# First stage of a two-layer network: router logits by one product per batch against a strip of zeros, and the zeros of the combine buffer stored one block later

## The chip, the cores and the metric

One core of a Trainium2 chip runs the whole program. The metric is the device time of one execution in microseconds (us). Three runs of the kernel before are given, and one more that was profiled.

## The reference, cut to what matters

The input is 8 batches of 512 tokens with 256 features. Layer 0 normalises them, runs a mixer and a mixture of 16 experts in which each expert picks its 64 best tokens of a batch, and layer 1 is attention and a second mixture. The change touches only the start of layer 0:

```
xn = _layernorm(x)                                   # (8, 512, 256)
...
router_logits = silu(xn @ router_w1) @ router_w2     # (8, 512, 16), hidden width 128
expert_probs = softmax(router_logits.transpose(0, 2, 1), axis=-1)    # over the 512 tokens
expert_weights, token_indices = top_k(expert_probs, 64)
...
zeros((512, 256)).at[token_indices].add(expert_out * expert_weights)
```

So the choice of tokens needs logits with one (batch, expert) pair per row, 8 x 16 = 128 rows, and 512 tokens along each row. The expert outputs are added into a buffer `f0` that has to be zero first. The mixer needs, per token, the factor `1 / sqrt(var * rstd^2 + eps)`, called `r2` in the kernel, and its square and negative.

## The kernel before, in words

The program is a row of blocks. In a block each engine has its own list of instructions, engines meet only at semaphores, and all engines meet at the block's end. A block's first instructions follow when the last engine of the block ahead is done. The blocks that matter here are `constants`, `layer0_norm`, `choose_tokens` and `layer0_mix_and_experts`, in this order. A batch is four tiles of 128 tokens, so a batch of x is 128 partitions x 4 x 256 numbers, 512 KB.

`layer0_norm` goes through the 8 batches:

- SP (the queue of the sync engine) loads x of a batch (line 206), stores the normalised batch (line 217), and loads weights (lines 210 to 212, 218). In its list the load of batch n+2 stands ahead of a wait for the normalised batch n and its store. A load also waits until the load two batches earlier has landed. At the end of the list stand eight stores of zeros into `f0`, 512 KB each (line 220). The tile `k.pad`, set in `constants`, is their source.
- VectorE takes statistics of batch n+1 (lines 307, 311, 313), normalises batch n (line 321), and copies the logits of batch n-3 out of PSUM (line 326).
- GpSimd raises `veps` of a batch to the power -0.5, 4 columns (line 281, `rstd`). After the eighth batch it works out `r2`, `r2sq` and `r2neg` for all 32 columns at once in six instructions (lines 286 to 296), one of them again a power (line 293).
- TensorE transposes batch n+1 (line 233, 8 instructions), multiplies batch n by `rw1` (line 241, `hidden`; the profile shows its two products as 4 passes of 512 columns), and multiplies batch n-1 by `rw2` (line 249, `logits`: four products with 16 columns each, in the profile 8 passes).
- ScalarE copies the transposed batch out of PSUM (line 267, two instructions) and then applies Silu to the hidden values (line 272), batch by batch.

`choose_tokens` turns the logits with four transposes (line 131) so that each of the 128 rows is a (batch, expert) pair, takes the row's negated maximum (line 151), the exponential (line 140, its function table is loaded first) and then eight rounds of picking eight maxima (lines 160 to 163).

`layer0_mix_and_experts` begins with loads by SP: the mixer weight (line 398), `w2` and `w3` of expert 0, and, when the first tile is free again, `w1` of expert 0 (line 396), then one store of zeros (line 401), and later the loads for expert 1 (line 396) and the filling of another buffer (line 416). GpSimd gathers tokens of experts 0 and 1 (line 644), waits for the eight zero stores of the block before (`m.zeroed`), and goes on with the mixer's factors (line 613). ScalarE and VectorE split the weights in two parts (lines 580, 746, 552, 728). TensorE starts with the mixer's projection (line 425); its second group needs a VectorE copy (lines 678, 679) that stands behind the splitting of the weights in VectorE's list.

Of the kernel before, what the change touches and what calls it, by code (L numbers as in the profile page):

```python
# [13 lines left out]
P = 128  # L14
# [93 lines left out]
def choose_tokens(nc, R, k):  # L108
# [11 lines left out]
    B = R.banks(3)  # L120
    row0_done, lgT, exp_done, listed, listedT, own_sem, nm = [sem(n) for n in ("row0_done", "lgT", "exp_done", "listed", "listedT", "dve", "nm")]
    with nc.Block() as block:
# [5 lines left out]
        @block.tensor  # L128
        def _(pe):
            for t in range(T):  # L130
                ins = nc.tensor.transpose(B[0][:, t * P:(t + 1) * P], k.logits[:, t].rearrange("p b e -> p (b e)"), k.ident[:])
            ins.then_inc(lgT, 1)
            pe.wait_ge(listed, 1)
            nc.tensor.transpose(B[1][:, 0:P], rows[:].rearrange("p a c -> p (a c)"), k.ident[:])
            nc.tensor.transpose(B[2][:, 0:P], share[:].rearrange("p a c -> p (a c)"), k.ident[:]).then_inc(listedT, 1)

        @block.scalar
        def _(act):
            act.wait_ge(nm, 1)
            nc.scalar.activation(ex[:], B[0][:], ACT.Exp, bias=neg_max[:], accum_out=total[:]).then_inc(exp_done, 1)  # L140

        @block.vector
        def _(dve):
# [6 lines left out]
            dve.wait_ge(lgT, 1)  # L150
            nc.vector.tensor_reduce(neg_max[:], B[0][:], AX.X, ALU.max, negate=True).then_inc(nm, 1)
# [26 lines left out]
            for par in range(2):  # L178
                half = slice(par * CAP, (par + 1) * CAP)
                for dst, bank in ((k.slot_row, B[1]), (k.slot_share, B[2])):  # L180
                    src = bank[half, 0:P].rearrange("p (t i e) -> p i e t", i=2, e=E0)[:, par]
                    own.step(nc.vector.tensor_copy(dst[half], src))
# [4 lines left out]
def layer0_norm(nc, R, k, m, x_b, xn_b, f_b, w):  # L187

    sb, sem = R.sb, R.sem
    rw1, rw2 = sb("rw1", [P, DC, RH]), sb("rw2", [P, E0])  # L190
# [7 lines left out]
    xT_ps, xT_sb, h_ps, h_sb, lg_ps, lg_sb, r_done = [sem(n) for n in ("xT_ps", "xT_sb", "h_ps", "h_sb", "lg_ps", "lg_sb", "r_done")]  # L198

    with nc.Block() as block:  # L200

        @block.sync
        def _(sp):
# [21 lines left out]
        def _(pe):  # L225
# [37 lines left out]
        def _(act):  # L263
            for n in range(NB):
# [7 lines left out]
                nc.scalar.activation(hT[:, n % 2, :], B[4 + n % 2][:], ACT.Silu).then_inc(h_sb, 1)  # L272

        @block.gpsimd
        def _(pool):
            own = Steps(pool, r_done, 7, 0)
            own.step(nc.gpsimd.memset(m.half[:], -0.5))
            own.wait()
# [4 lines left out]
            flat_rstd = rstd[:].rearrange("p b t -> p (b t)")  # L283
            flat_var = mv[:, :, :, 1].rearrange("p b t -> p (b t)")
            pool.wait_ge(rstd_done, NB)
            own.step(nc.gpsimd.tensor_tensor(small[:, 0, :], flat_rstd, flat_rstd, ALU.mult))
            own.wait()
            own.step(nc.gpsimd.tensor_tensor(small[:, 1, :], small[:, 0, :], flat_var, ALU.mult))
            own.wait()
            land(pool, k)  # L290
            own.step(nc.gpsimd.tensor_scalar(small[:, 2, :], small[:, 1, :], RMS_EPS, None, ALU.add))
            own.wait()
            own.step(nc.gpsimd.tensor_tensor(m.r2[:], small[:, 2, :], m.half[:], ALU.pow))
            own.wait()
            own.step(nc.gpsimd.tensor_tensor(m.r2sq[:], m.r2[:], m.r2[:], ALU.mult))
            own.step(nc.gpsimd.tensor_scalar(m.r2neg[:], m.r2[:], -1.0, None, ALU.mult))
            own.wait()
            own.end()

        @block.vector  # L300
        def _(dve):
# [22 lines left out]
            def logits(n):  # L324
                dve.wait_ge(lg_ps, n + 1)
                nc.vector.tensor_copy(k.logits[:, :, n, :], B[6 + n % 2][:, 0:T * E0].rearrange("p (t e) -> p t e", e=E0)).then_inc(lg_sb, 1)

            statistics(0)
            for n in range(NB):
# [3 lines left out]
                if n >= 3:  # L333
                    logits(n - 3)
            for n in range(NB - 3, NB):
                logits(n)
            dve.wait_ge(lg_sb, NB)


def layer0_mix_and_experts(nc, R, k, m, xn_rows, xn_b, f_rows, xs_g, none_rows, wsw_d, w1_d, w2_d, w3_d):  # L340
# [46 lines left out]
    with nc.Block() as block:  # L387

        @block.sync
        def _(sp):  # L390
# [1622 lines left out]
```

## Time and profile before

| what | value |
|---|---|
| three runs | 1783.84, 1784.66, 1787.1 us (median 1784.66) |
| profiled execution | 1782.32 us |
| its span, first to last instruction | 1780.6 us |
| TensorE busy | 1573.8 us, 88% of the span |
| VectorE, ScalarE, GpSimd busy | 1171.3, 922.1, 729.9 us |
| mean granted TensorE clock | 0.938 of full speed |

Times are microseconds from the span's start, and a matmul's end is modelled. In a timeline row the first number is the start, the second the time the group took, then engine, line, operation, written tile and read tiles, shapes and the count; the bracket is the idle time of the engine before it and what ended that. PE is TensorE, PEld its weight loads, DVE VectorE, ACT ScalarE, POOL GpSimd, SPq the DMA queue of SP. "PEclk" is the granted TensorE clock as a share of full speed (1.00 is 2.4 GHz, 0.50 is 1.2 GHz).

### The profile page before, as it was taken

To read this page: it belongs to the slowest core of one execution; us is meant where nothing else is said; L and a number is where in the kernel's file an instruction comes from. 1 tells how busy PE (TensorE), PEld (TensorE's weight loads), DVE (VectorE), ACT (ScalarE), POOL (GpSimd) and SP (SyncE) were. 2 spreads that over 40 slices of the span, in tenths; PEclk is the share of its full clock that TensorE was granted. 3 is DMA by queue.
4 is the path that set the end of the run, shared out by engine and by line. 5 is a ranking of instruction groups with operands and counts; after the bars stand their busy time and mean duration, and the time that the engine had idled before them with its cause. 6 is when DMAs were issued, how large, how long until landed. Compare 5 with 4: busy or idle time off the path is not lost.

```text
span 1780.6 us, 27053 instructions
## 1 busy us (share of the span) xinstructions
PE 1573.8 (88%) x9562; PEld 1141.8 (64%) x9562; DVE 1171.3 (66%) x1851; ACT 922.1 (52%) x1428; POOL 729.9 (41%) x661
## 2 busy tenths in 40 slices
PE   6269999999999829963899999999999999999975
PEld 4147787777777716641677777777777777777631
DVE  6536756756765536647666666777777777777647
ACT  2134554454454322310455556767776767676645
POOL 4213533443353254412233323455555555555410
PEclk9689999999999958985899999999999999999976
DMA  6423644644433167953334244666666666767464
GB/s 228 165 83 95 150 111 100 173 89 114 106 74 104 16 191 267 323 196 113 106 99 122 94 137 127 187 165 180 171 179 177 178 179 170 187 165 192 109 186 152
DMA packets 218919, 265.39 MB, mean 149 GB/s; under 512 B 19616, under 2 KB 160416, under 8 KB 218784
## 3 DMA queue, kind: packets, MB, share of 16 engines
q1 hardware_dynamic: 191904, 227.92, 42.2%
q0 software_dynamic: 26880, 35.73, 11.2%
q8 instruction: 77, 1.26, 0.3%
q14 instruction: 58, 0.48, 0.1%
HBM read 174.30 MB, written 88.75 MB: 148 GB/s over the span
## 4 chain that ended last, share of the span: by engine, by line
PE 38%; SPq 4%; DVE 4%; DMA 2%; ACT 1%; issue 1%; POOL 0%; DVEq 0%; ACTq 0%
PE a_hidden_bank L93 15%; PE a_bank L93 8%; PE a_bank L1519 5%; PE a_max_bank L1488 5%; PE a_score_bank L1509 3%; DMA a_ka<-qk 2%; SPq L1311 2%; SPq L1315 1%; PE a_max_bank L1534 1%; DVE a_neg_max L1784 1%; PE a_bank L1526 1%; DVE a_w20lo L1825 1%; ACT a_xThi L1667 1%; DVE a_hT1lo L1815 0%; SPq L1377 0%
## 5 line engine op out<-in xcount | busy, mean ns | idle before, releaser
L1645 ACT ACTIVATE a_prob<-a_score_bank 128x1024 f32<-128x1024 f32 x240 | 246.2, 1026 | 254.5 <-PE a_score_bank L1509 218.7
L1784 DVE TENSOR_REDUCE a_neg_max<-a_max_bank 128x2 f32<-128x1024 f32 x249 | 304.1, 1221 | 90.7 <-PE a_max_bank L1488 90.4
L1441 POOL DMA_INDIRECT fs<-a_y,a_token x80 | 127.1, 1589 | 188.9 <-ACT a_y L1693 165.1
L1488 PE MATMUL a_max_bank<-a_ka,a_qa 48*128 48x512 f32 x498 | 127.7, 509 | 23.2 <-DVE a_neg_max L1784 13.1
L1519 PE MATMUL a_bank<-a_prob,a_va 128*32 128x512 f32 x1024 | 145.8, 643 | 0.8 <-ACT a_prob L1645 0.6
L1807 DVE SCALAR_TENSOR_TENSOR a_tg<-a_tg,a_hidden_bank 128x512 f32<-128x512 f32 x112 | 76.8, 686 | 83.2 <-ACT a_tg L1655 83.2
L651 POOL DMA_INDIRECT f<-e_ye,c_slot_row x64 | 100.9, 1577 | 74.2 <-issue 50.5
L1509 PE MATMUL a_score_bank<-a_qa,a_ka 50*128 50x512 f32 x480 | 100.7, 415 | 5.4 <-DMA a_qa<-a_ml 3.0
L425 PE MATMUL e_bank<-m_wqkv,x_rows 128*128 128x512 f32 (+1 forms) x256 | 92.4, 506 | 14.7 <-DVE e_qkv L679 13.3
L739 DVE TENSOR_TENSOR e_h<-e_bank,e_sge 128x512 f32<-128x512 f32 x64 | 44.3, 692 | 85.8 <-ACT e_sge L563 85.3
L1488 PEld LDWEIGHTS a_max_bank<-a_ka,a_qa 48*128 48x128 f32 x498 | 47.9, 189 | 70.0 <-DVE a_neg_max L1784 27.6
L93 PE MATMUL a_hidden_bank<-a_xThi,a_w31hi 128*128 128x256 f32 x288 | 89.8, 312 | 0.0
L1655 ACT ACTIVATE a_tg<-a_hidden_bank 128x512 f32<-128x512 f32 x112 | 67.2, 600 | 41.9 <-PE a_hidden_bank L93 41.4
L644 POOL DMA_INDIRECT e_xg<-xn,c_slot_row x64 | 70.8, 1106 | 43.7 <-issue 43.7
L93 PE MATMUL e_bank<-e_w3hi,e_heThi 128*128 128x256 f32 x256 | 81.1, 317 | 7.8 <-DVE e_heTlo L743 7.8
L1811 DVE TENSOR_TENSOR a_h<-a_hidden_bank,a_tg 128x512 f32<-128x512 f32 x112 | 77.5, 692 | 13.0 <-PE a_hidden_bank L93 1.2
L93 PE MATMUL a_hidden_bank<-a_xThi,a_w11hi 128*128 128x256 f32 x288 | 85.0, 295 | 0.0
L93 PE MATMUL a_hidden_bank<-a_xThi,a_w31lo 128*128 128x256 f32 x288 | 82.5, 287 | 0.0
L93 PE MATMUL a_hidden_bank<-a_xTlo,a_w31hi 128*128 128x256 f32 x288 | 82.5, 286 | 0.0
L425 PEld LDWEIGHTS e_bank<-m_wqkv,x_rows 128*128 128x128 f32 x256 | 49.0, 197 | 52.1 <-issue 34.5
L93 PE MATMUL a_hidden_bank<-a_xTlo,a_w11hi 128*128 128x256 f32 x288 | 81.9, 284 | 0.0
L93 PE MATMUL a_hidden_bank<-a_xThi,a_w11lo 128*128 128x256 f32 x288 | 81.7, 284 | 0.0
(350 smaller groups left out, 4772.9 us busy)
## 6 DMA issues: line engine op xcount, KB each, us to landing
a_raw<-in_W SPq DMA_DIRECT2D x120, 512.0 KB, 4.9
e_raw<-in_w SPq DMA_DIRECT2D x48, 512.0 KB, 4.4
a_qa<-qk SPq DMA_DIRECT2D x192, 64.0 KB, 3.7
a_ka<-qk SPq DMA_DIRECT2D x192, 64.0 KB, 3.2
xs<-c_pad SPq DMA_DIRECT2D x20, 516.0 KB, 8.5
a_xg<-xs SPq DMA_DIRECT2D x20, 516.0 KB, 4.7
qk<-p_hi SPq DMA_DIRECT2D x32, 256.0 KB, 5.7
qk<-p_lo SPq DMA_DIRECT2D x32, 256.0 KB, 5.5
```

The costliest lines, as they stand in the source:

```text
L93: ins = nc.tensor.matmul(out, a[i][x], b[l][y], start=first and n == m == 0, stop=last and n == len(pairs) - 1 and m == 2)
L425: ins = nc.tensor.matmul(bank[:, 0:f1 - f0], m.xnT[:, n, ch, t * P:(t + 1) * P], m.wqkv[:, ch, f0:f1], start=ch == 0, stop=ch == DC - 1)
L644: nc.gpsimd.indirect_dma_start(xg[u][:, t, :], None, xn_rows, bass.IndirectOffsetOnAxis(k.slot_row[:, e, t:t + 1], 0)).then_inc(xg_in[u], 16)
L651: nc.gpsimd.indirect_dma_start(f_rows, bass.IndirectOffsetOnAxis(k.slot_row[:, e, t:t + 1], 0), ye[:, t, :], None, compute_op=ALU.add).the ...
L1441: nc.gpsimd.indirect_dma_start(f_rows, bass.IndirectOffsetOnAxis(token[x % 4][:, t:t + 1], 0), y[:, t, :], None, compute_op=ALU.add).then_ ...
L1488: nc.tensor.matmul(max_bank(g, m)[:, s, :], qa[q][rows, p, t * P:(t + 1) * P], ka[q][rows, p, :], start=True, stop=True).then_inc(p1_ps, 1)
L1509: nc.tensor.matmul(score_bank(g, u)[:, s, :], ka[q][rows, p, j * P:(j + 1) * P], qa[q][rows, p, :], start=True, stop=True).then_inc(s_ps, 1)
L1519: ins = nc.tensor.matmul(OB[rows, :], va[g % NR][:, j, rows], prob[j % 2][:, h_, :], start=j == 0, stop=j == T - 1, tile_position=(0, 32 * ...
L1645: nc.scalar.activation(prob[j % 2][:, 2 * p:2 * p + 2, :], score_bank(g, u)[:], ACT.Exp, scale=float(D) ** -0.5).then_inc(p_done, 1)
L1784: nc.vector.tensor_reduce(neg_max[:, g % 2, :, T * p + t], max_bank(g, m)[:], AX.X, ALU.max, negate=True).then_inc(mx_done, 1)
L1807: nc.vector.scalar_tensor_tensor(tg[:], tg[:], 1.0, GATE[:], ALU.add, ALU.mult).then_inc(act_done, 1)
L1811: nc.vector.tensor_tensor(h[:], VALUE[:], tg[:], ALU.mult).then_inc(h_done, 1)
```

## The change

In `layer0_norm` `rw2` becomes a strip of 240 columns: GpSimd writes zeros into all of it, SP waits for that (`half_set`) and loads the 16 weight columns into its columns 112 to 127. The logits of batch n are one product of 128 columns of this strip with the hidden values, so that only rows 16n to 16n+15 of the result are not zero. All eight products add up in one PSUM bank, which is then the transposed matrix that the choice needs. ScalarE copies it to `k.logits` once, at the end; VectorE's eight copies and `choose_tokens`' four transposes go. The loads of x run two batches further ahead, the loads of `wqkv` and `wout` stand behind the store of batch 3, `r2` and its companions are worked out batch by batch, 4 columns at a time, and the eight stores of zeros into `f0` move to `layer0_mix_and_experts`, behind the load of `w1` of expert 0.

```diff
 choose_tokens:
-            for t in range(T):
-                ins = nc.tensor.transpose(B[0][:, t * P:(t + 1) * P], k.logits[:, t].rearrange("p b e -> p (b e)"), k.ident[:])
-            ins.then_inc(lgT, 1)
...
-            nc.scalar.activation(ex[:], B[0][:], ACT.Exp, bias=neg_max[:], accum_out=total[:]).then_inc(exp_done, 1)
+            nc.scalar.activation(ex[:], k.logits[:], ACT.Exp, bias=neg_max[:], accum_out=total[:]).then_inc(exp_done, 1)
...
-            dve.wait_ge(lgT, 1)
-            nc.vector.tensor_reduce(neg_max[:], B[0][:], AX.X, ALU.max, negate=True).then_inc(nm, 1)
+            nc.vector.tensor_reduce(neg_max[:], k.logits[:], AX.X, ALU.max, negate=True).then_inc(nm, 1)

 layer0_norm, SP:
-            sp.dma_start(rw2[:], w["rw2"]).then_inc(r_in, 16)
-            sp.dma_start(m.wqkv[:], w["wqkv"]).then_inc(m.w_in, 16)
+            sp.wait_ge(half_set, 2)
+            sp.dma_start(rw2[:, P - E0:P], w["rw2"]).then_inc(r_in, 16)
+            load_x(2)
+            load_x(3)
             for n in range(NB):
-                if n + 2 < NB:
-                    load_x(n + 2)
+                if n + 4 < NB:
+                    load_x(n + 4)
                 sp.wait_ge(xn_done, n + 1)
                 sp.dma_start(at(xn_b, n), xn[n % 2][:]).then_inc(xn_out[n % 2], 16)
-            sp.dma_start(m.wout[:], w["wout"]).then_inc(m.w_in, 16)
-            for c in range(NB):
-                sp.dma_start(at(f_b, c), k.pad[:, :, 0:D]).then_inc(m.zeroed, 16)
+                if n == 3:
+                    sp.dma_start(m.wqkv[:], w["wqkv"]).then_inc(m.w_in, 16)
+                    sp.dma_start(m.wout[:], w["wout"]).then_inc(m.w_in, 16)

 layer0_norm, TensorE, logits(n):
-                if n >= 2:
-                    pe.wait_ge(lg_sb, n - 1)
-                for t in range(T):
-                    ins = nc.tensor.matmul(B[6 + n % 2][:, t * E0:(t + 1) * E0], hT[:, n % 2, t * P:(t + 1) * P], rw2[:], start=True, stop=True)
-                ins.then_inc(lg_ps, 1)
+                first = (NB - 1 - n) * E0
+                nc.tensor.matmul(B[6][:], rw2[:, first:first + P], hT[:, n % 2, :], start=n == 0, stop=n == NB - 1).then_inc(lg_ps, 1)

 layer0_norm, ScalarE, at the end of its list:
+            act.wait_ge(lg_ps, NB)
+            nc.scalar.activation(k.logits[:], B[6][:], ACT.Copy).then_inc(lg_sb, 1)
+            act.wait_ge(lg_sb, 1)

 layer0_norm, GpSimd:
+            first.step(nc.gpsimd.memset(rw2[:], 0.0))
...
             for n in range(NB):
+                own = Steps(pool, r_done, 6, n)
+                now = slice(n * T, (n + 1) * T)
                 pool.wait_ge(veps_done, n + 1)
                 nc.gpsimd.tensor_tensor(rstd[:, n, :], veps[:, n, :], m.half[:, 0:T], ALU.pow).then_inc(rstd_done, 1)
-            pool.wait_ge(rstd_done, NB)
-            own.step(nc.gpsimd.tensor_tensor(small[:, 0, :], flat_rstd, flat_rstd, ALU.mult))
+                pool.wait_ge(rstd_done, n + 1)
+                own.step(nc.gpsimd.tensor_tensor(small[:, 0, now], flat_rstd[:, now], flat_rstd[:, now], ALU.mult))
...
+                own.step(nc.gpsimd.tensor_tensor(m.r2[:, now], small[:, 2, now], m.half[:, now], ALU.pow))
...

 layer0_norm, VectorE:
-            def logits(n):
-                dve.wait_ge(lg_ps, n + 1)
-                nc.vector.tensor_copy(k.logits[:, :, n, :], B[6 + n % 2][:, 0:T * E0].rearrange("p (t e) -> p t e", e=E0)).then_inc(lg_sb, 1)
...
 layer0_mix_and_experts, SP:
             for i in (1, 2, 0):
                 load(i, 0)
+            for c in range(NB):
+                sp.dma_start(at(f_b, c), k.pad[:, :, 0:D]).then_inc(m.zeroed, 16)
             sp.dma_start(none_rows, k.pad[:, :, 0:D]).then_inc(filled, 16)
```

The six `r2` instructions of a batch, with the waits between them, stand in GpSimd's list behind that batch's `rstd` and ahead of the next batch's.

## Rows read from the trace of the kernel before

**Rows 1.** The stretches of the program: busy time of each engine, granted clock, DMA

```profile
0.00:51.00 51.00, 32.03 (x160) 22.18 (x160) 27.52 (x112) 15.28 (x26) 19.25 (x26) 1.00 0.73 244
...
200.00:300.00 100.00, 97.00 (x461) 72.95 (x459) 65.12 (x94) 47.54 (x96) 37.77 (x33) 1.00 0.49 122
```

**Rows 2.** Timeline of SP's queue in the first block

```profile
13.48 0.51 SPq L206 DMA_DIRECT2D n_x<-in_x  x1
...
40.76 9.81 SPq L220 DMA_DIRECT2D f<-c_pad  x8
```

**Rows 3.** Timeline of VectorE in the first block, last batch

```profile
34.83 1.41 DVE L307 BATCH_NORM_STATS2 n_stats<-n_x 128x6 f32<-128x256 f32 x4 [1.06 <-DMA n_x<-in_x]
...
38.37 1.41 DVE L321 TENSOR_SCALAR n_xn<-n_x,n_mv,n_rstd 128x256 f32<-128x256 f32 x4
```

**Rows 4.** Timeline of TensorE, ScalarE and VectorE towards the first block's end

```profile
26.15 1.98 PE L241 MATMUL n_bank<-x_rows,n_rw 128*128 128x512 f32 x4
...
41.70 0.94 PEld L233 LDWEIGHTS n_bank<-c_ident,n_xn 128*128 128x128 f32 x8
...
42.83 1.98 PE L241 MATMUL n_bank<-x_rows,n_rw 128*128 128x512 f32 x4
...
44.85 0.60 ACT L272 ACTIVATE n_hT<-n_bank 128x512 f32<-128x512 f32 x1 [2.07 <-PE n_bank L241]
...
45.34 1.08 ACT L267 ACTIVATE x_rows<-n_bank 128x512 f32<-128x512 f32 x2
...
46.48 1.98 PE L241 MATMUL n_bank<-x_rows,n_rw 128*128 128x512 f32 x4 [0.87 <-ACT x_rows L267]
...
48.30 1.91 PE L249 MATMUL n_bank<-n_rw,n_hT 128*128 128x16 f32 x16
...
50.25 0.23 DVE L326 COPY c_logits<-n_bank 128x64 f32<-128x64 f32 x1 [0.73 <-PE n_bank L249]
```

**Rows 5.** Timeline of GpSimd in the first block

```profile
9.79 1.05 POOL L281 TENSOR_TENSOR n_rstd<-n_veps,m_half 128x4 f32<-128x4 f32 x1 [6.00 <-DVE n_veps L313]
...
37.05 1.29 POOL L281 TENSOR_TENSOR n_rstd<-n_veps,m_half 128x4 f32<-128x4 f32 x1 [3.66 <-DVE n_veps L313]
...
38.41 0.24 POOL L286 TENSOR_TENSOR n_small<-n_rstd 128x32 f32<-128x32 f32 x1
...
39.20 0.43 POOL L291 TENSOR_SCALAR n_small<-n_small 128x32 f32<-128x32 f32 x1 [0.21 <-POOL n_small L288]
...
39.71 5.46 POOL L293 TENSOR_TENSOR m_r<-n_small,m_half 128x32 f32<-128x32 f32 x1
...
45.45 0.32 POOL L296 TENSOR_SCALAR m_r2neg<-m_r 128x32 f32<-128x32 f32 x1
```

**Rows 6.** Timeline of the second block's first microseconds

```profile
51.08 1.28 ACT L140 ACT_TABLE_LOAD   x1 [1.98 <-PEq L200]
...
51.78 0.69 DVE L151 TENSOR_REDUCE ct_neg_max<-ct_bank 128x1 f32<-128x512 f32 x1 [0.18 <-PE ct_bank L131]
52.51 0.69 ACT L140 ACTIVATE ct_ex<-ct_bank,ct_neg_max 128x512 f32<-128x512 f32 x1
```

**Rows 7.** Timeline of the third block's start: who takes what SP loads

```profile
81.82 0.47 SPq L401 DMA_DIRECT2D fs<-c_pad  x1
...
85.86 1.06 ACT L552 ACTIVATE e_w10hi<-e_raw 128x1024 fp32r<-128x1024 f32 x1 [5.74 <-DMA e_raw<-in_w]
...
106.09 0.24 POOL L613 TENSOR_SCALAR e_small<-e_ssq 128x8 f32<-128x8 f32 x1 [20.14 <-issue]
...
118.78 1.05 ACT L552 ACTIVATE e_w11hi<-e_raw 128x1024 fp32r<-128x1024 f32 x1
```

**Rows 8.** Time from issue to landing of the zero stores and first combines

```profile
DMA to landing us min/median/max: 3.7/5.4/9.5
```

**Rows 9.** Timeline of TensorE: two projection groups of equal size, third block

```profile
91.55 4.43 PE L425 MATMUL e_bank<-m_wqkv,x_rows 128*128 128x512 f32 x8 [11.03 <-DVE e_qkv L679]
...
97.09 2.85 PE L425 MATMUL e_bank<-m_wqkv,x_rows 128*128 128x512 f32 x8 [1.11 <-DVE e_qkv L679]
```

More of the change, by code:

```diff
@@ L179, in _ @@
                 half = slice(par * CAP, (par + 1) * CAP)
-                for dst, bank in ((k.slot_row, B[1]), (k.slot_share, B[2])):
+                for dst, bank in ((k.slot_row, B[0]), (k.slot_share, B[1])):
                     src = bank[half, 0:P].rearrange("p (t i e) -> p i e t", i=2, e=E0)[:, par]
@@ L184, in _, with layer0_norm @@
             own.end()
-def layer0_norm(nc, R, k, m, x_b, xn_b, f_b, w):
+def layer0_norm(nc, R, k, m, x_b, xn_b, w):
     sb, sem = R.sb, R.sem
-    rw1, rw2 = sb("rw1", [P, DC, RH]), sb("rw2", [P, E0])
+    rw1, rw2 = sb("rw1", [P, DC, RH]), sb("rw2", [P, 2 * P - E0])
     x, xn = [sb(f"x{u}", [P, T, D]) for u in range(NB)], [sb(f"xn{u}", [P, T, D]) for u in range(2)]
@@ L272, in _ @@
                 nc.scalar.activation(hT[:, n % 2, :], B[4 + n % 2][:], ACT.Silu).then_inc(h_sb, 1)
+            act.wait_ge(lg_ps, NB)
+            nc.scalar.activation(k.logits[:], B[6][:], ACT.Copy).then_inc(lg_sb, 1)
+            act.wait_ge(lg_sb, 1)
         @block.gpsimd
         def _(pool):
-            own = Steps(pool, r_done, 7, 0)
-            own.step(nc.gpsimd.memset(m.half[:], -0.5))
-            own.wait()
+            flat_rstd = rstd[:].rearrange("p b t -> p (b t)")
+            flat_var = mv[:, :, :, 1].rearrange("p b t -> p (b t)")
@@ L279, in _ @@
+            first = Steps(pool, half_set, 2, 0)
+            first.step(nc.gpsimd.memset(m.half[:], -0.5))
+            first.step(nc.gpsimd.memset(rw2[:], 0.0))
+            first.wait()
+            first.end()
             for n in range(NB):
+                own = Steps(pool, r_done, 6, n)
+                now = slice(n * T, (n + 1) * T)
                 pool.wait_ge(veps_done, n + 1)
                 nc.gpsimd.tensor_tensor(rstd[:, n, :], veps[:, n, :], m.half[:, 0:T], ALU.pow).then_inc(rstd_done, 1)
-            flat_rstd = rstd[:].rearrange("p b t -> p (b t)")
@@ L284, in _ @@
-            flat_var = mv[:, :, :, 1].rearrange("p b t -> p (b t)")
-            pool.wait_ge(rstd_done, NB)
-            own.step(nc.gpsimd.tensor_tensor(small[:, 0, :], flat_rstd, flat_rstd, ALU.mult))
[L287 to L298, printed above, removed]
+                pool.wait_ge(rstd_done, n + 1)
+                own.step(nc.gpsimd.tensor_tensor(small[:, 0, now], flat_rstd[:, now], flat_rstd[:, now], ALU.mult))
@@ new lines, in _ @@
+                own.wait()
+                own.step(nc.gpsimd.tensor_tensor(small[:, 1, now], small[:, 0, now], flat_var[:, now], ALU.mult))
+                own.wait()
+                land(pool, k)
+                own.step(nc.gpsimd.tensor_scalar(small[:, 2, now], small[:, 1, now], RMS_EPS, None, ALU.add))
+                own.wait()
+                own.step(nc.gpsimd.tensor_tensor(m.r2[:, now], small[:, 2, now], m.half[:, now], ALU.pow))
+                own.wait()
+                own.step(nc.gpsimd.tensor_tensor(m.r2sq[:, now], m.r2[:, now], m.r2[:, now], ALU.mult))
@@ L300, in _ @@
+                own.step(nc.gpsimd.tensor_scalar(m.r2neg[:, now], m.r2[:, now], -1.0, None, ALU.mult))
+                own.wait()
+                own.end()
         @block.vector
@@ L332, in _, with layer0_mix_and_experts @@
                 normalised(n)
[L333 to L340, printed above, removed]
+def layer0_mix_and_experts(nc, R, k, m, xn_rows, xn_b, f_rows, f_b, xs_g, none_rows, wsw_d, w1_d, w2_d, w3_d):
     sb, sem = R.sb, R.sem
@@ L1901, in constants @@
     k.pad, k.token = R.sb("pad", [P, T, ROW]), R.sb("token", [P, NT], I32)
-    k.logits = R.sb("logits", [P, T, NB, E0])
+    k.logits = R.sb("logits", [P, S])
     k.slot_row, k.slot_share = R.sb("slot_row", [P, E0, NB * CAP // P], U32), R.sb("slot_share", [P, E0, NB * CAP // P])
@@ L1958, in build @@
             with ExitStack() as ctx:
[L1959 removed]
+                layer0_norm(nc, Room(nc, ctx, "n0_"), k, m, tiled(x), tiled(xn0), w)
             with ExitStack() as ctx:
```

13 lines of the change are left out of this document (6 added, 7 removed).

## The prediction, made before the changed kernel ran

> **What bounds the kernel now.** I read the stretches first. In the first block, up to 51 us, no engine is full: TensorE works 32 of 51 us, VectorE 27.5, GpSimd 19. In the experts TensorE works 97 of 100 us [rows 1], so nothing there makes up or swallows a shift: what the first blocks gain or lose goes through to the end nearly whole. The chain of waits that the profile follows back from the last instruction does not reach back to these blocks, so they are read from their own timelines.
>
> The second view is SP's queue. The load of batch 3 is issued at 13.48, behind the wait for the first normalised batch [rows 2], and VectorE's statistics of batch 7 begin at 34.83 after a wait for that batch's load [rows 3]: loads that come late pace every second batch. At the end of the block SP issues the eight zero stores for 9.81 us, to 50.57 [rows 2].
>
> The third view is the end of the block on TensorE [rows 4]: transposes of batch 7 at 41.70, hidden product of batch 6 at 42.83, Silu at 44.85, copies of batch 7 at 45.34, hidden product of batch 7 at 46.48, both last logits from 48.30, VectorE's last copy 50.25 to 50.48. So two ends lie side by side, VectorE's at 50.48 and SP's at 50.57; taking either away alone would give nothing. The reader is to see that the block is paced by late loads and then by TensorE and ScalarE handing a batch to each other.
>
> **The change part by part.**
>
> *Loads.* With x two batches further ahead and `wqkv` behind them, the waits for loads go. What is late next? VectorE needs 3.54 us a batch (34.83 to 38.37 [rows 3]). TensorE needs 1.13 for transposes (41.70 to 42.83) and 1.82 for the hidden product (46.48 to 48.30), which is 0.455 for each of 4 passes [rows 4].
>
> *Logits.* One product of 512 columns is 2 passes like those, 0.91 us. TensorE's batch is then 1.13 + 1.82 + 0.91 = 3.86 us. The hidden product of batch 2 stood at 26.15 [rows 4], and nothing ahead of it changes much. Four batches later comes batch 6: 26.15 + 15.44 = 41.59, against 42.83, so 1.24 us earlier. VectorE's eight copies of 0.23 lie beside other work and are worth nothing by themselves.
>
> *GpSimd's chain.* This is the added wait. The six instructions for `r2` of a batch now stand ahead of the next batch's `rstd`, and VectorE's normalising waits for that, TensorE behind it. Before, they ran once, behind everything. From the rows [rows 5]: from the end of the last `rstd` (37.05 + 1.29 = 38.34) to the start of the second power 1.37; that power on 4 columns instead of 32, taken as the 1.05 of the first `rstd`; from its end (39.71 + 5.46 = 45.17) to the end of the last step (45.45 + 0.32) 0.60; 0.07 to the next start (38.34 to 38.41); the next `rstd` 1.05. Sum 4.14 us. The two steps with a scalar took 0.43 and 0.32 on 32 columns, and the same kind on 8 columns 0.24 [rows 7], which takes off 0.27: 3.87. I take 3.95, nearer the row with few columns. The first `rstd` ends at 9.79 + 1.05 = 10.84, so the eighth ends at 10.84 + 7 x 3.95 = 38.49, and the batch is normalised 1.46 later (1.41 and a hand-over), at 39.95. TensorE asks for it at 41.59 - 1.13 = 40.46. So GpSimd hides under TensorE, by half a microsecond only.
>
> The upper bound comes from `rstd` itself: 1.05 in the first, which ran beside statistics, and 1.29 in the last, which ran beside normalising [rows 5]. With 1.29 for both powers and the 32-column steps a batch is 4.62. In the new order VectorE has no normalising to do while GpSimd works at `rstd`, since it is waiting for that, so I take 1.05. The Trainium skill, GPSIMD Engine Reference, section Key points, says that GpSimd shares its memory interfaces with VectorE and contends with VectorE instructions that use both read ports. The 0.24 us between the two rows agrees with some contention; by that rule, if normalising counts among such instructions, the upper price would hold and the time would be the slower rival's below.
>
> *The block's end.* Two last logits products are 4 passes, 1.98 as in a hidden group, instead of 1.91; then ScalarE's copy of 128x512, 0.60 as its Silu of that shape, instead of VectorE's 0.23 [rows 4]: +0.44. End 50.48 - 1.24 + 0.44 = 49.68. SP's zero stores no longer hold it, and its last `xn` store has long been issued. The strip's zeros and the wait for them lie ahead of SP's fifth transfer and cost nothing: TensorE first needs `rw2` after 20 us. `wqkv` and `wout` have until the third block.
>
> *The second block.* The maximum waited 0.18 for the transposes; but the exponential also needs its table, ready at 51.08 + 1.28 = 52.36, and started at 52.51 [rows 6]. So -0.15.
>
> *The third block.* Eight stores of zeros now stand in SP's queue behind `w1` of expert 0 and ahead of all else. At the old pace they are issued from 81.82 to 91.63; the slowest landing was 9.5 [rows 8], so all have landed by 101.1. GpSimd waits for them ahead of its factors, which start at 106.09 for another reason [rows 7]: 5 us of cover, and past it each microsecond would be paid. Expert 1's loads now start near 92 instead of 88 and have until 118.78 [rows 7]. The gathers of experts 0 and 1 share the DMA engines with the stores; expert 0's are issued before them. What is on the path is `w1` of expert 0, for which ScalarE waited 5.74 us [rows 7]. It is ahead of the zeros in its queue, so the cost lies between nothing and one store slipped in beside it, 9.81 / 8 = 1.23. I take 0.2, near the low end, because one store of zeros already followed it before [rows 7].
>
> *Sum:* -1.24 + 0.44 - 0.15 + 0.2 = -0.75 us. The profiled execution took 1782.32 us with a span of 1780.6; that gives 1781.6. The median of the runs shown is 2.3 us above the profiled one, so against it the sum is 1783.9, and that is my number.
>
> **The rivals.**
>
> *Slower: GpSimd paces the block.* At 4.62 us a batch, batch 7 is normalised at 10.84 + 32.34 + 1.46 = 44.64 instead of 40.46: 4.18 later, the sum +3.43, 1788.1 us against the median. It decides from 41.21, where the gain is gone, which is 4.13 us a batch. For it speaks the thin cover of 0.5 us and `rstd` at 1.29 in the later batches; against it that those ran beside normalising, and that steps on 4 columns are shorter. Mixed prices between 4.13 and 4.62 give 1784.7 to 1788.1.
>
> *Faster: the clock of the third block.* Two projection groups of the same eight passes took 4.43 and 2.85 us, the first after an idle stretch at the lower level of the clock [rows 9]. The blocks ahead of it now end at another moment, so the clock may rise one or two such groups earlier: 1.58 each, with two -0.75 - 3.16 = -3.9, 1780.8 us. It can also rise later, 1787.1. Nothing in the rows makes either likely; TensorE's idle stretch in the second block is hardly shorter.
>
> *No gain: the zeros collide.* `w1` of expert 0 lands 1.23 later instead of 0.2, and the sum is +0.3: 1784.9 us. For it speaks that DMA is the only thing ScalarE waits for there; against it the order of the queue.
>
> **How the numbers follow.** A measurement of this kernel can tell about 0.2% from no change, 3.6 us. Forecast 0.60 (1783.4 to 1785), GpSimd as pace 0.17, clock 0.10, zeros colliding 0.08, something later in the program 0.05. Faster by over 0.2% needs the clock case, 0.10, and some of the rest: 0.12. Slower needs GpSimd's full price with a late clock on top, 0.07, and the rest, 0.03: 0.10. Within 0.2%: 0.78. The range goes from the clock case to GpSimd's: 1780.8 less 0.8, by which the lowest run lies under the median, and GpSimd's upper price less the small chance of its last part: 1780.0 to 1787.8.
>
> **What would show it.** Right: statistics of batch 3 onwards with no wait for loads; hidden products some 3.9 us apart and that of batch 6 near 41.6; GpSimd about 4 us a batch; the second block starting some 0.8 us sooner; zero stores landed by about 101 and the factors still started by the squares; ScalarE's first split of `w1` as far behind the third block's start as before. Wrong: TensorE's transposes waiting for normalising batch after batch, with GpSimd busy from one `rstd` to the next over 4.13 us; a wait of GpSimd ahead of the factors for the stores; or a total that moves by more than 3.6 us, which nothing in these blocks should give.

## The result, and the profile after

The changed kernel took 1778.62 us (median of 6 runs, 1773.1 to 1779.14) against 1784.19 for the kernel before in the same comparison: ratio 0.9961, 95% interval [0.9945, 0.9977]. Its profiled execution took 1778.88 us with a span of 1776.8 against 1780.6. That is faster by twice the 0.2% that I had called the least that can be told apart. I had forecast 1783.9 and no change. Here and in all that follows, the ratios leave out five single executions, of either kernel or a variant, that took 2044 to 5170 us.

The first block, TensorE's list from the transposes of batch 7 on (columns as in [rows 4]):

```profile
40.64 1.04 PE L231 MATMUL n_bank<-c_ident,n_xn 128*128 128x128 f32 x8
41.61 1.98 PE L239 MATMUL n_bank<-x_rows,n_rw 128*128 128x512 f32 x4
43.43 1.02 PE L245 MATMUL n_bank<-n_hT,n_rw 128*128 128x512 f32 x2
45.26 1.98 PE L239 MATMUL n_bank<-x_rows,n_rw 128*128 128x512 f32 x4 [0.81 <-ACT x_rows L262]
47.08 1.98 PE L245 MATMUL n_bank<-n_hT,n_rw 128*128 128x512 f32 x4
```

The hidden product of batch 6 starts at 41.61, where 41.59 was forecast. GpSimd in the same block, first and last of eight batches:

```profile
9.90 1.05 POOL L285 TENSOR_TENSOR n_rstd<-n_veps,m_half 128x4 f32<-128x4 f32 x1 [5.88 <-DVE n_veps L314]
...
37.18 1.04 POOL L285 TENSOR_TENSOR n_rstd<-n_veps,m_half 128x4 f32<-128x4 f32 x1
```

VectorE, the last two normalisations; behind its first batch it waits for no load of x any more, and here for GpSimd:

```profile
34.34 1.38 DVE L322 TENSOR_SCALAR n_xn<-n_x,n_mv,n_rstd 128x256 f32<-128x256 f32 x4 [0.49 <-POOL n_rstd L285]
38.25 1.38 DVE L322 TENSOR_SCALAR n_xn<-n_x,n_mv,n_rstd 128x256 f32<-128x256 f32 x4 [2.53 <-POOL n_rstd L285]
...
50.56 0.68 DVE L147 TENSOR_REDUCE ct_neg_max<-c_logits 128x1 f32<-128x512 f32 x1
```

ScalarE across the block's end; the table load shows that the second block starts 0.96 us sooner than in [rows 6]:

```profile
49.09 0.60 ACT L269 ACTIVATE c_logits<-n_bank 128x512 f32<-128x512 f32 x1 [1.22 <-PE n_bank L245]
50.12 1.28 ACT L137 ACT_TABLE_LOAD   x1 [0.43 <-PEq L196]
51.42 0.72 ACT L137 ACTIVATE ct_ex<-c_logits,ct_neg_max 128x512 f32<-128x512 f32 x1
```

The third block, first SP's queue, then ScalarE, then GpSimd [rows 7]:

```profile
73.81 0.37 SPq L390 DMA_DIRECT2D e_raw<-in_w_swiglu  x1
74.23 7.66 SPq L388 DMA_DIRECT2D e_raw<-in_w  x3
81.93 1.05 SPq L394 DMA_DIRECT2D f<-c_pad  x2
```

```profile
79.18 1.06 ACT L574 ACTIVATE e_wswhi<-e_raw 128x1024 fp32r<-128x1024 f32 x1 [26.95 <-DMA e_raw<-in_w_swiglu]
86.22 1.06 ACT L546 ACTIVATE e_w10hi<-e_raw 128x1024 fp32r<-128x1024 f32 x1 [5.98 <-DMA e_raw<-in_w]
```

```profile
107.07 0.25 POOL L607 TENSOR_SCALAR e_small<-e_ssq 128x8 f32<-128x8 f32 x1 [22.26 <-ACT e_squares L516]
```

The block starts 1.06 us sooner (its first load at 73.81; before, at 74.87), and the factors start 0.98 us *later* than in [rows 7]: everything won in the first block is gone by 107 us, and more. So the gain of the whole must come from somewhere else. I paired the ScalarE and VectorE instructions of each trace with those of the kernel before and took the median difference of their starts, in us, in stretches of 20 us (negative is sooner; `before_again` is a second trace of the kernel before, and shows what differs without any change):

```
from us       60     100     440     780     820     840     960    1640    1780
before_again   0.03   0.37   -2.79   -3.18   -2.64   -2.63   0.87    1.99   -0.06
after         -1.05   0.98    0.74   -0.18   -2.87   -3.76  -1.85   -3.84   -3.77
after_again   -0.58   0.85    1.81    1.28   -1.25   -1.61  -0.30   -2.01   -1.71
```

The reader is to see two things. Two traces of one kernel already differ by some 3 us in the middle, so no single stretch of one trace proves much. But from 780 to 960 us both traces of the changed kernel gain (1.7 and 1.6 us, at 840 even 3.6 and 2.9), where `before_again` loses 4. At 816 us layer 1's attention block starts, of which the diff touches no line.

### The profile page after: what moved, and what is told of

The parts are those of the page before. It is cut to its first block, busy times and chain, and to the rows that moved or that the text cites. A ratio compares the mean times of both kernels' runs of the same rounds, so it can differ in the third digit from the quotient of the medians.

```text
span 1776.8 us, 26993 instructions
## 1 busy us (share of the span) xinstructions
PE 1572.8 (89%) x9510; PEld 1136.2 (64%) x9510; DVE 1170.1 (66%) x1843; ACT 922.4 (52%) x1429; POOL 741.5 (42%) x704
## 4 chain that ended last, share of the span: by engine, by line
PE 39%; DVE 5%; SPq 4%; DMA 3%; ACT 2%; issue 2%; POOL 0%; DVEq 0%; ACTq 0%
PE a_hidden_bank L93 16%; PE a_bank L93 8%; PE a_bank L1513 5%; PE a_max_bank L1482 5%; PE a_score_bank L1503 3%; DMA a_ka<-qk 3%; DVE a_neg_max L1778 2%; SPq L1305 2%; SPq L1309 2%; PE a_max_bank L1528 1%; DVE a_w20lo L1819 1%; PE a_bank L1520 1%; ACT a_xThi L1661 1%; ACT a_prob L1639 1%; DVE a_raw L1826 0%
```

## The experiments

**What could reach so far.** The page's section on queues has a line for each kernel that I had passed over; the changed kernel's:

```profile
q8 instruction: 77, 1.26, 0.3%
```

That is 77 packets of 16 KB, and I took them for TensorE's instructions, since its lists in the trace before hold 19,798 rows, 257 for each packet; the runs below, in which rows added to TensorE's list move them, bear this out. I call such a packet a refill. The change takes 110 rows out in the first two blocks, so every later refill comes at another place of the program. In the kernel before one falls on the attention block's start. SP's queue there, ScalarE's first split of a weight, and the queues' traffic in that window, kernel before:

```profile
816.10 0.37 SPq L1344 DMA_DIRECT2D a_xg<-xn  x1
816.52 2.46 SPq L1338 DMA_DIRECT2D a_raw<-in_Ws  x2
```

```profile
825.61 1.06 ACT L1674 ACTIVATE a_w31hi<-a_raw 128x1024 fp32r<-128x1024 f32 x1 [20.27 <-DMA a_raw<-in_Ws]
```

```profile
q1 hardware_dynamic: 1654, 2.38, 83.6%
q8 instruction: 1, 0.02, 1.2%
```

The same of the changed kernel, with no such packet in its window of the same length:

```profile
815.92 0.37 SPq L1338 DMA_DIRECT2D a_xg<-xn  x1
816.35 1.01 SPq L1332 DMA_DIRECT2D a_raw<-in_Ws  x2
```

```profile
823.05 1.06 ACT L1668 ACTIVATE a_w31hi<-a_raw 128x1024 fp32r<-128x1024 f32 x1 [17.89 <-DMA a_raw<-in_Ws]
```

From the first load's issue to the first split: 9.51 us before, 7.13 after. The changed kernel has a refill at its third block's start instead, from 0.3 us ahead of that block's first load.

The theories, with the letters that the expectations use. **A** stands for two of them: in `before_pad55` and `after_pad140`, that the gain is the first block's own and goes through to the end; in the expectations ahead of these, that it is made after the changed blocks, where the moments of clock changes and of loads fall otherwise from run to run. **B**: a part of the change shortens something later, always in the same place. **C**, which says what that something is: the gain comes from the refills' new places, in TensorE's code. **D**, formed later: a refill of VectorE's code delays the third block. Each comparison is against the kernel before.

**Both kernels again, and the two halves of the change.** `zeros_alone` is the kernel before with only the eight zero stores moved; `all_but_zeros` is the changed kernel with them left in the first block.

```diff
 zeros_alone, layer0_norm, SP:
-            for c in range(NB):
-                sp.dma_start(at(f_b, c), k.pad[:, :, 0:D]).then_inc(m.zeroed, 16)
 layer0_mix_and_experts, SP, behind load(i, 0):
+            for c in range(NB):
+                sp.dma_start(at(f_b, c), k.pad[:, :, 0:D]).then_inc(m.zeroed, 16)
 all_but_zeros: the changed kernel with these lines the other way round
```

> The kernel before, unchanged, as a second trace of it. Theory A (the gain is made after the changed blocks, where the moments of clock changes and of loads fall otherwise from run to run): ratio 1.000, within 0.002, but this trace differs from the first one of the same kernel by 1 to 4 us between 720 and 880 us and in attention. Theory B (a part of the change shortens something later, always in the same place): ratio 1.000, and this trace agrees with the first within 1 us all the way.

> The changed kernel, unchanged, as a second trace of it. Both theories: ratio 0.995 to 0.998. Theory A: second block 1.0 us earlier than before, third block's factors up to 1.0 later, and a gain after 720 us that is not the same size as the 2.6 us (740 to 880 us) and 1.4 us (attention) of the first trace. Theory B: the same sizes at the same places within 0.5 us.

> The kernel before with only the eight zero stores moved to the third block. The first block ends where VectorE's last copy ends, 50.5 us, so the second starts at most 0.1 us earlier; the third block's first load lands about 1 us later after its issue if the stores' place is what made it late. Theory A: ratio 0.998 to 1.002, whatever comes later. Theory B with the zeros as the cause: 0.996 to 0.998.

> The changed kernel with the eight zero stores left at the end of the first block's queue. The stores then end about 51 to 52 us and hold the first block, so the second starts no earlier than before; the third block's first load lands 4.1 us after its issue again if the zeros' place made it late, and its factors start within 0.3 us of before. Theory A: ratio 0.997 to 1.001. Theory B with the zeros as the cause: 1.000; with the rest as the cause: 0.996.

Measured: 0.9997 [0.9985, 1.001]; 0.9975 [0.9963, 0.9987]; 1.0 [0.9986, 1.0014]; 0.998 [0.9968, 0.9991]. Moving the zeros alone is worth nothing, as forecast (its second block starts at 51.15 us, before 51.09). Leaving them where they were keeps the gain within the intervals. That they would hold the first block did not show: the second block starts at 50.60, 0.5 us sooner than before and as in `after_again` (50.61). The first split of the attention block comes 7.52 us after the first load, in `zeros_alone` 9.67.

**Late loads.** The changed kernel with SP's loads in the order of before.

```diff
-            load_x(2)
-            load_x(3)
+            sp.dma_start(m.wqkv[:], w["wqkv"]).then_inc(m.w_in, 16)
             for n in range(NB):
-                if n + 4 < NB:
-                    load_x(n + 4)
+                if n + 2 < NB:
+                    load_x(n + 2)
...
-                    sp.dma_start(m.wqkv[:], w["wqkv"]).then_inc(m.w_in, 16)
-                    sp.dma_start(m.wout[:], w["wout"]).then_inc(m.w_in, 16)
+            sp.dma_start(m.wout[:], w["wout"]).then_inc(m.w_in, 16)
```

> The changed kernel with SP's loads in the first block in the order of before (x two batches less ahead, the mixer's weights early and late). TensorE's code is as in the changed kernel. By the prediction's steps the loads pace every second batch again: hidden product of batch 6 near 42.8 instead of 41.6, second block 1.0 to 1.3 us later than in the changed kernel. If the strip or GpSimd's order made the gain instead, the second block starts at 50.1 to 50.6 as in the changed kernel. Theory C: the late gain at attention's start is there all the same; ratio 0.9965 to 0.999. Theory A: the shift by a microsecond may change what comes later by any sign.

Measured: 0.9992 [0.9977, 1.0008], just above the 0.9965 to 0.999 expected, and not told apart from the kernel before. The second block starts at 52.28 us, 2.2 later than in the changed kernel and 1.2 later than before: what the first block gains is the earlier loads' alone. That it becomes a loss is not GpSimd's doing: VectorE normalises batches 4 and 6 some 2.1 us after the start of the statistics that waited for a load, as before, and for the last batch GpSimd waits 1.10 us for VectorE. The loads came later: from their issue to the statistics that waited for them 4.61, 4.91 and 4.78 us, before 4.47, 4.52 and 4.55. From the last hidden product to the second block the new order takes 4.87 us, the old one 4.61. Why the loads took longer was not tried. The first split stays fast, 7.94 us; TensorE's code is the changed kernel's.

**The code's place put back, and moved further.** Semaphore increments that nobody waits for, at the head of TensorE's list in `choose_tokens`: 110 in the changed kernel (`after_code_back`, the count of before), 146 in the kernel before (`before_code_new`; with the 110 that is 256 rows more than in the changed kernel, about one whole refill, so that later refills fall at the same instructions as there), 180 in the changed kernel (`after_code_clear`).

```diff
 choose_tokens, TensorE:
+            for _ in range(110):
+                land(pe, k)
             pe.wait_ge(listed, 1)
```

> The changed kernel with 110 semaphore increments by TensorE in the second block, where TensorE waits for 20 us: as many TensorE instructions as the change took away, so that the refills of TensorE's code (16 KB, one DMA) fall again where they fell before. Theory C (where a refill meets the first loads of a block they land late; the change moved the refills): the refill is back at the start of the attention block, the first weight split there is 2.4 us later relative to the block's start than in the changed kernel, the mixer weight of the third block lands 1.1 us earlier after its issue (3.7 to 4.2 instead of 4.8 to 5.4); ratio 0.998 to 1.0005. Theory A (only the moments of clock changes matter): attention starts as in the changed kernel, ratio 0.996 to 0.998.

> The kernel before with 146 semaphore increments by TensorE in the second block: 110 and 146 make 256, the step of the refills, so they fall where the changed kernel has them. Theory C: attention's first split 2.4 us earlier after the block's start, the third block's mixer weight 1.1 us later; ratio 0.997 to 0.9995, without any of the change. Theory A: nothing moves in either place, ratio 1.000 within 0.0015.

> The changed kernel with 180 such increments: a refill some 76 TensorE instructions behind the third block's start and one some 70 ahead of the attention block's start, so neither start meets one. Theory C: the mixer weight lands 3.7 to 4.2 us after its issue, attention starts as fast as in the changed kernel, and the kernel is about 1 us faster than the changed one: ratio 0.995 to 0.998. Theory A: as the changed kernel, 0.996 to 0.998, with the mixer weight at 4.8 to 5.4 us.

`after_code_back` took 0.9988 [0.9975, 1.0001]. Its second block starts as early as in the changed kernel, at 50.26, but the refill is back on the attention block's start and the first split with it, 9.98 us after the first load:

```profile
813.45 0.37 SPq L1340 DMA_DIRECT2D a_xg<-xn  x1
813.87 2.79 SPq L1334 DMA_DIRECT2D a_raw<-in_Ws  x2
```

```profile
823.43 1.06 ACT L1670 ACTIVATE a_w31hi<-a_raw 128x1024 fp32r<-128x1024 f32 x1 [20.74 <-DMA a_raw<-in_Ws]
```

So the same change, with the code's place of before, is worth 2.1 us by its ratio, with an interval that includes no gain, where the changed kernel's two ratios were worth 7.0 and 4.5. The intervals touch; the medians are 1782.33 us here, and 1778.62 and 1779.08 for the changed kernel. The other two missed in time, by a mistake of mine: an increment takes TensorE 0.15 us, not the 0.05 I had counted on, and in `before_code_new` they stand ahead of the logits' transposes (the maximum starts at 75.16 us instead of 51.78, and the time is 1.01 [1.0085, 1.0116]); in `after_code_clear` they outlast the choice, the third block starts at 79.23 (1.0006 [0.999, 1.0021]). Their attention blocks still answer: no refill there, and the split after 7.62 and 7.45 us. Their third blocks went against theory C: `before_code_new` was to have the weight later there and had it after 3.66 us, and `after_code_clear` was to have it after 3.7 to 4.2 us and had it after 5.08, with a refill of TensorE 2.8 us behind the first load all the same.

**The same without a cost on the path.** 55 increments in the kernel before, where TensorE waits for its first batch.

```diff
 layer0_norm, TensorE:
+            for _ in range(55):
+                land(pe, k)
             def transpose_x(n):
```

> The kernel before with 55 added semaphore increments at the head of TensorE's list of the first block, where TensorE waits 9.4 us for its first data; 55 x 0.15 us = 8.3 us, so they should hide there. Every later refill of TensorE's instructions then falls 55 instructions earlier in the program, and nothing else is changed. Theory C (the refill that falls on the start of the attention block costs 2.4 to 3 us there): the second block starts unchanged near 51.1 us, the two load issues ahead of the attention block's first split take about 1.0 us instead of 2.46, the first split comes some 7.2 to 7.9 us after the block's first load instead of 9.5, and the time is 0.998 to 0.999 of the kernel before. Theory A (the gain is that of the first block and goes through; the place of the code does not matter): 1.000, and the first split 9.5 us after the first load.

0.999 [0.9972, 1.0008], by itself not told apart from no change. The second block did not stay: it started 3.1 us later. The waits for the loads of batches 5 and 7 grew from 0.82 and 1.06 us to 1.57 and 2.16, and behind the second TensorE fell to the lower clock. Why those loads came later was not tried either. The attention block is as theory C has it:

```profile
817.83 0.37 SPq L1346 DMA_DIRECT2D a_xg<-xn  x1
818.25 1.01 SPq L1340 DMA_DIRECT2D a_raw<-in_Ws  x2
```

```profile
825.48 1.06 ACT L1676 ACTIVATE a_w31hi<-a_raw 128x1024 fp32r<-128x1024 f32 x1 [18.41 <-DMA a_raw<-in_Ws]
```

7.65 us. In the paired starts this trace runs 3.0 us behind that of the kernel before at 440 us, 1.73 at 780, and 0.75 *ahead* at 960: 2.5 us won around the start of the attention block by the added increments alone.

**Both refills cleared, and GpSimd's chain at the end.** `after_pad140` has 55 increments in `layer0_norm` and 85 in `choose_tokens`, both under waits of TensorE. `r2_last` is the changed kernel with `r2` worked out once, behind all batches:

```diff
             for n in range(NB):
...
-                own.step(nc.gpsimd.tensor_tensor(m.r2[:, now], small[:, 2, now], m.half[:, now], ALU.pow))
...
+            pool.wait_ge(rstd_done, NB)
...
+            own.step(nc.gpsimd.tensor_tensor(m.r2[:], small[:, 2, :], m.half[:], ALU.pow))
```

> The changed kernel with 55 added increments at the head of TensorE's list of the first block and 85 at the head of its list of the second, where it waits some 21 us (85 x 0.15 = 12.8 us). Both should hide. Theory C: refills move on by 140 instructions, to where neither the third block's nor the attention block's first loads are being issued; the second block starts at 50.1 to 50.6 us, the first split of the attention block 7.2 to 7.9 us after its first load, the wait for the third block's first weight drops from 5.4 towards 3.7 to 4.8, and the time is 0.9955 to 0.9975 of the kernel before. Theory A: the gain of the first block alone, 0.9990 to 1.000.

> The changed kernel with GpSimd's six instructions for r2 taken out of the loop over batches and run once behind it, as in the kernel before. If TensorE and ScalarE pace the first block (3.65 us a batch, GpSimd's 3.92 hidden), the second block starts as in the changed kernel, 50.1 to 50.6 us, and the time is that of the changed kernel, 0.996 to 0.998. If GpSimd's 3.92 us a batch is the pace, the block ends up to 6 x 0.27 = 1.6 us sooner, near 48.7 us, unless the r2 chain at the end holds the second block up.

`after_pad140`: 0.996 [0.9944, 0.9975], the maximum of the second block at 49.83 us, the first split of the attention block after 7.11 us. One part missed: the third block's first weight, issued at 73.08, is split at 78.11, after 5.03 us and not 3.7 to 4.8, although no refill of TensorE falls there. One packet of the other instruction queue does, in the window from 73 to 78.1 us:

```profile
q14 instruction: 1, 0.01, 0.7%
```

`r2_last`: 0.9965 [0.9949, 0.9982]. Its maximum starts at 50.42 us, in the changed kernel at 50.56: GpSimd's chain is hidden there. TensorE's hidden products stand 3.65 us apart as in the changed kernel, up to the last at 45.12. And `rstd` costs more again, as its third to last instance shows:

```profile
25.32 1.29 POOL L284 TENSOR_TENSOR n_rstd<-n_veps,m_half 128x4 f32<-128x4 f32 x1 [2.08 <-DVE n_veps L313]
```

**VectorE's code.** In q14, the other queue, a refill stood at 66.8 us before and stands at 74.9 in the changed kernel, whose VectorE list is 9 instructions shorter ahead of it. `pad140_dve9` puts them back as increments.

```diff
 after_pad140, layer0_norm, VectorE:
+            for _ in range(9):
+                land(nc.vector, k)
             statistics(0)
```

> after_pad140 with 9 added semaphore increments at the head of VectorE's list of the first block, where it waits for its first batch. The change removed 9 instructions from VectorE, and the refill of the other engines' queue that stood at 66.8 us before stands at 74.9 to 77.6 in every kernel with the change's code; with 9 added it should stand near 66 us again. Theory D (that refill, falling between the issue and the landing of the third block's first weight, delays it): the weight's split comes 3.7 to 4.2 us after its issue instead of 5.03, the third block runs some 1 us earlier from there on than in after_pad140, and the time is 0.9950 to 0.9970 of the kernel before. Rival (the refill is beside the point, something else of the changed first block delays the weight): 4.8 to 5.4 us again and the time of after_pad140, 0.996.

0.9957 [0.9942, 0.9972]. The refill is back at 65.4 us, and the weight is split 3.68 us after its issue:

```profile
73.35 0.37 SPq L396 DMA_DIRECT2D e_raw<-in_w_swiglu  x1
```

```profile
77.03 1.06 ACT L580 ACTIVATE e_wswhi<-e_raw 128x1024 fp32r<-128x1024 f32 x1 [25.28 <-DMA e_raw<-in_w_swiglu]
```

All traces together, in us. A refill's time is counted from the issue of the block's first load, a split's too; "780 to 960" is the change of the paired starts over that stretch, against the first trace of before:

```
                third block:                  attention block:                 ratio
                q8 refill  q14 refill  split  q8 refill  split  780 to 960
before            none       -8.0      4.19     +0.8      9.51     0            1
before_again      none       -7.8      3.71     +1.9     10.05    +4.05         0.9997
zeros_alone       none       -8.0      3.68     +2.2      9.67    +1.34         1.0
after_code_back   none       +1.2      4.22     +0.9      9.98    +5.26         0.9988
before_pad55      none       -8.0      4.18     none      7.65    -2.48         0.999
before_code_new   none       -8.0      3.66     none      7.62    -1.47         1.01
late_loads        none       +1.7      4.76     none      7.94    -1.61         0.9992
all_but_zeros     +1.0       +1.4      4.84     none      7.52    -2.55         0.998
after             -0.3       +1.1      5.37     none      7.13    -1.67         0.9961
after_again       +1.0       +1.2      4.82     none      7.38    -1.58         0.9975
after_code_clear  +2.8       +1.3      5.08     none      7.45    -2.56         1.0006
r2_last           +1.4       +2.2      5.72     none      7.65    -2.12         0.9965
after_pad140      none       +2.3      5.03     none      7.11    -2.46         0.996
pad140_dve9       none       -7.9      3.68     none      7.55    -0.44         0.9957
```

*The attention block.* The four traces with a refill behind the first issue need 9.5 to 10.1 us to the split, the ten without one 7.1 to 7.9, whichever kernel it is. The long issue of 2.46 us is no sure sign: in `before_again` and `zeros_alone`, where the refill comes later, the two issues took 1.01 us and the split was as late. Over the stretch the four lie at 0 to +5.3, mean 2.7, the ten at -2.6 to -0.4, mean -1.9: 4.6 us apart, with no overlap. The split explains half of that, 2.3. The rest goes with TensorE's clock behind it: over the 100 us from the block's first load the mean granted clock is 0.76 to 0.80 in the four and 0.81 in each of the ten. That the late split causes it is the nearest reason and was not tried by itself. The first trace of the kernel before, on which the prediction rests, is the best of its four by over 1 us in this stretch.

*The third block.* The split comes after 3.7 to 4.2 us in the six traces where VectorE's refill is long over, and after 4.2 to 5.7 in the eight where it falls behind the first issue, 1.1 us later in the mean. The two groups touch, since `after_code_back` has that refill and 4.22. And in five of the eight a refill of TensorE stands there too (mean 5.2, against 4.7 of the other three). So what speaks for VectorE's refill by itself is one pair of traces, `after_pad140` and `pad140_dve9`.

Theory C holds at the attention block, where the delay came with the refill and left with it in either kernel; at the third block it missed. Theory D is supported and not more. Neither form of A holds: the late gain stands in one place, and `after_code_back` has the first block's gain without it. The last kernel, `pad140_dve9`, is not told apart in time from the changed one; both beat the kernel before.

## Why the prediction was wrong

*The step that failed* is the one in the first paragraph, that what the first blocks gain or lose is all there is to reckon with, and with it "a total that moves by more than 3.6 us, which nothing in these blocks should give". The change also removes instructions, and so moves the refills of all that follows. The term that is missing is about -4.6 us around the attention block's start, 2.3 of it the later weight and the rest behind it. The prediction had only a chance of 0.05 for "something later in the program", and no term. The place was to be had from the trace before, from the line of q8 and then the window shown above, which I did not read, as no line of the diff stands there.

*The first block* came out near the sum, -1.22 at the hidden product of batch 6 and +0.26 at the block's end, -0.96 us together, against -1.24 + 0.44 = -0.8. But the first of these holds two errors that cancel, and so it is luck. TensorE's batch took 3.65 us, a quarter of the way from batch 2 (27.02) to batch 6 (41.61), not 3.86: the three groups overlap, 0.97 + 1.82 + 0.86 between their starts. And batch 2 stood at 27.02 instead of 26.15 [rows 4], since the hidden product of batch 0 took 3.35 us against 2.60. Its passes took 1.06 us each until the clock rose from the lower level, and 0.59 behind that; the clock's record puts the rise at 21.29 us here and at 19.68 in the trace of [rows 4]. This is not the change's doing: in `before_again` the clock rose at 21.51 and batch 2 stood at 27.09. The kernel before hardly feels it, as loads pace it (second block at 51.09 and 51.12 us in its two traces). The changed kernel does, as there TensorE goes from batch to batch: its second block starts at 50.13, in `after_again` at 50.61 (rise at 22.48) and in `after_pad140` at 49.41 (19.80). So in the traces with the changed first block its gain is 0.5 to 1.7 us, the larger the earlier the clock rises, and the prediction's row of batch 2 came from a trace with an early rise.

*GpSimd's chain* took 3.92 us a batch (from `rstd` to `rstd` at the end), forecast 3.95, and the slower rival did not come. But that is longer than TensorE's 3.65, not shorter: the chain hid because it was ahead at the start, and by batch 7 its lead was down to 1.0 us (normalised by 39.63, transposed from 40.64). `rstd` took 1.04 to 1.05 beside statistics or a waiting VectorE, and 1.29 again in `r2_last`, beside normalising [rows 5]. The Trainium skill, GPSIMD Engine Reference, section Key points, has GpSimd and VectorE contend for shared interfaces with some kinds of VectorE instruction; these two rows of one instruction agree with contention, and whether normalising is of these kinds no run shows.

*The second block* gained 0.26 from its table load to the maximum's start (0.70 in [rows 6], 0.44 now), but the exponential waits for its table, as forecast: from table load to exponential it took 1.30 us instead of 1.43, -0.13 against the -0.15 of the sum.

*The third block* was mis-sized: +0.2 forecast, about 2.0 measured in the changed kernel's trace (from 1.06 sooner at its start to 0.98 later at the factors). Of that the first weight is 1.18 (5.37 against 4.19 us). The wait for `w1`, the forecast term, is 0.24 (7.04 from split to split against 6.80), which is not told from chance: with the zero stores behind `w1` that stretch is 6.5 to 7.2 us in nine traces, without them 6.5 to 6.9 in five. The rest, 0.62, is the way from there to the factors, which runs from 20.04 to 21.29 in all traces and 20.23 and 21.29 in the two of the kernel before. So the term left out is the first weight's. Two refills stand beside it in the changed kernel; with TensorE's moved away it still took 5.03 us, with VectorE's moved too 3.68. The zeros collide with nothing that the time shows, as forecast: `zeros_alone` is 1.0.

*The clock rival*, -3.9 us, came nearer to the size of the gain, but its place and cause were others. What follows the third block also moves between traces of one kernel, by nearly as much as that rival: `before_again` runs 2.8 us ahead of the first trace at 440 us.

*What the terms make together:* -0.96 in the first block, -0.13 in the second, +2.04 in the third up to the factors, and -4.6 in the mean of all traces at the attention block: -3.65 us. The changed kernel's two ratios give gains of 4.1 to 9.8 us and of 2.3 to 6.6, so the sum lies in the second interval and just under the first. *What stays open* is where the rest of the first would be: from 960 us to the end traces of one kernel differ by as much. Open too is how a refill holds the loads up. That both share the DMA engines is the nearest reason; no run shows it.

## What to carry to other kernels

Here, adding or removing instructions of TensorE or VectorE moved its code's refills in later blocks. Before an unexplained gain is put down to a change, look whether a refill left, or came upon, the first loads of a block that nothing hides; some idle instructions under a wait of that engine tell it, and can move a bad one. And an expected gain in one block should be looked for in that block's own rows, in more than one trace: here the first block gained what was summed, by luck, and the total fell for another reason.

## What the runs showed of the hardware

A refill of TensorE's code (16 KB, 0.9 to 1.9 us in the queue) behind the issue of the attention block's first loads goes with 2.3 us more, in the mean, until the first weight can be used. One of VectorE's code (8 KB) at the third block goes with about 1.1 us more, part of which can be TensorE's. The Trainium skill, Runtime: NRT & Kernel Launch, section Instruction fetch mechanics, says that an engine's instructions come in blocks of 16 KB, 256 of them, and that crossing such a boundary is "mostly hidden". TensorE's packets agree in size; the other queue's hold 8 KB, and there the measurement decides. The packet at the attention block's start was not hidden.

The moment at which TensorE's clock rose in the first block lay between 19.3 and 22.8 us in the fourteen traces, and 1.8 us apart in two traces of one kernel.

A semaphore increment by TensorE with nothing to wait for took 0.15 us (146 in a row in `before_code_new`).
